# Hidden values split ahead of the next tile's norm, and ahead of its scale

## The edit

On ScalarE, `hidden_high` of this pair is issued ahead of `norm` of the next pair's second tile, no longer behind it. On VectorE, `hidden_low` is issued ahead of `acc_scales` of that tile, no longer behind it. Neither function is altered, and no other order.

```diff
@@ ScalarE, second phase, one step
                 if s.has(1):
                     first_row2(s.pair(1), ())
                     first_row_right2(s.pair(1), y_product_at(p, A12))
+                hidden_high(p, 2)
+                if s.has(1):
                     norm(s.tile(1, 1), s.acc(1, 1), (za_done, 2 * p + 6))
-                hidden_high(p, 2)
                 if s.has(1):
                     second_row2(s.pair(1), ((y_done, y_product_at(p, A22)),))
@@ VectorE, second phase, one step
                 if s.has(1):
                     pair_statistics(s, 1, 1)
                     y_low(s.pair(1), A11, y11[:])
+                hidden_low(p, 2)
+                if s.has(1):
                     acc_scales(s.tile(1, 1))
-                hidden_low(p, 2)
                 weighed_sum(s.acc(0, 1), s.tile(0, 1), 1, second_bank[:], (low_done, 4 * p + 3))
```

## The program it belongs to

```python
x = x + gnn(layernorm(x), edges, W, b)      # first phase and the gathers
z = layernorm(x)                            # second phase from here
base   = z @ base_W.T + base_b
shared = (z @ shared_A.T) @ shared_B.T      # rank 16
gate   = softmax(z @ router_W.T + router_b) # 6 experts, best 2 kept, renormalised
h      = z @ routed_A                       # 6 experts x rank 16
routed = sum_e gate_e * (h_e @ routed_B_e)
x = x + base + shared + routed
```

## Baseline

| what | value |
| --- | --- |
| median of 3 runs (lowest, highest) | 2184.48 us (2183.88, 2186.34) |
| the profiled execution, its span | 2182.27 us, 2180.5 us |
| TensorE busy | 1986.5 us (91%) |
| VectorE, ScalarE, GpSimd busy | 68%, 41%, 42% |
| TensorE busy from 1300 to 1500 us | 183.77 us of 200 |
| TensorE's granted clock in the five stretches of 200 us from 1100 to 2100 us | 0.95 to 0.98 |
| matmul of 128x512 with wr_hi and left_lo, mean of 1008 | 392 ns |
| TensorE waiting for the transposable hidden values (line 1522) from 1060 us on | 13.0 us, 7 times |

### One profiled run, no edit

One profiled execution on the slowest core, in us unless ns is written; L12 is line 12 of the kernel. 1 busy time (PEld: TensorE's weight loads), 2 busy tenths in 40 slices (PEclk: granted clock), 3 DMA queues, 4 the chain that ended last, 5 costly groups with the idle time before them and its releaser, 6 DMA issues.

```text
span 2180.5 us, 31608 instructions
## 1 busy us (share of the span) xinstructions
PE 1986.5 (91%) x9583; PEld 1627.0 (75%) x9583; DVE 1473.3 (68%) x3525; ACT 900.9 (41%) x1533; POOL 917.8 (42%) x954
## 2 busy tenths in 40 slices
PE   7999999999999999638999999999989999899999
PEld 6777777777778788426777787777777777777777
DVE  6878888787776666536666665666656666566665
ACT  4455555555555555423333333333333333333332
POOL 1703444444335200154555445454445444544540
PEclk9999999999999999868999999999999999999999
DMA  6524445454444443742333332333223323333321
GB/s 252 187 102 166 171 172 179 157 193 150 172 126 165 124 166 126 249 106 59 86 96 88 91 93 73 87 90 97 76 77 89 96 76 85 84 93 83 80 65 49
DMA packets 148959, 260.20 MB, mean 119 GB/s; under 512 B 56077, under 2 KB 75357, under 8 KB 148822
## 3 DMA queue, kind: packets, MB, share of 16 engines
q1 hardware_dynamic: 99478, 237.85, 30.4%
q0 software_dynamic: 49344, 20.85, 7.6%
HBM read 273.80 MB, written 129.74 MB: 185 GB/s over the span
## 4 chain that ended last, share of the span: by engine, by line
issue 51%; POOL 27%; PE 10%; DVE 5%; ACT 3%; DMA 2%; POOLq 1%; DVEq 0%; SPq 0%; ACTq 0%
POOL acc L828 14%; POOL piece L797 2%; POOL counted L764 2%; POOL pw L899 2%; POOL counts L778 2%; POOL xpw L706 2%; POOL tick_pool L681 2%; POOL slots L785 1%; DVE xn L1817 1%; PE bo L1488 1%; PE bo L1337 1%; PE bo L1490 1%; PE bo L1492 1%; PE bo L1339 1%; PE bo L1341 1%
## 5 line engine op out<-in xcount | busy, mean ns | idle before, releaser
L828 POOL DMA_INDIRECT acc<-h_rows,row_now x312 | 494.1, 1584 | 111.5 <-issue 111.2
L1348 PE MATMUL bo<-wr_hi,left_hi 128*128 128x512 f32 x1008 | 403.7, 401 | 17.5 <-issue 10.5
L1352 PE MATMUL bo<-wr_hi,left_lo 128*128 128x512 f32 x1008 | 394.9, 392 | 0.0
L1350 PE MATMUL bo<-wr_lo,left_hi 128*128 128x512 f32 x1008 | 394.6, 391 | 0.0
L706 POOL TENSOR_TENSOR xpw<-xpin,neg_half 128x1 f32<-128x1 f32 x79 | 72.7, 921 | 506.1 <-DVE xpin L1659 506.1
L1488 PE MATMUL bo<-wr_hi,sum_hi 128*128 128x512 f32 x624 | 252.0, 404 | 0.0
L1492 PE MATMUL bo<-wr_hi,sum_lo 128*128 128x512 f32 x624 | 246.0, 394 | 0.0
L1490 PE MATMUL bo<-wr_lo,sum_hi 128*128 128x512 f32 x624 | 245.8, 394 | 0.0
L1348 PEld LDWEIGHTS bo<-wr_hi,left_hi 128*128 128x128 f32 x1008 | 190.5, 189 | 67.7 <-issue 31.2
L899 POOL TENSOR_TENSOR pw<-pin,neg_half 128x1 f32<-128x1 f32 x79 | 75.0, 949 | 370.2 <-DVE pin L2034 370.0
L1352 PEld LDWEIGHTS bo<-wr_hi,left_lo 128*128 128x128 f32 x1008 | 190.2, 189 | 40.5
(11 more groups left out here) (229 smaller groups left out, 4373.5 us busy)
## 6 DMA issues: line engine op xcount, KB each, us to landing
xn<-x SPq DMA_DIRECT2D x79, 512.0 KB, 4.4
r_rows<-xn SPq DMA_DIRECT2D x79, 512.0 KB, 2.7
acc<-r_rows SPq DMA_DIRECT2D x79, 512.0 KB, 4.3
out<-acc SPq DMA_DIRECT2D x79, 512.0 KB, 3.1
h_rows<-hrow SPq DMA_DIRECT2D x144, 256.0 KB, 2.2
acc<-h_rows,row_now POOLq DMA_INDIRECT x312, 3.8
wr_raw<-w_t SPq DMA_DIRECT2D x16, 256.0 KB, 6.2
piece<-base_t SPq DMA_DIRECT2D x64, 64.0 KB, 4.2
```

The costliest lines, as they stand in the source:

```text
L828: nc.gpsimd.indirect_dma_start(to[:], None, h_dram, bass.IndirectOffsetOnAxis(ap=at, axis=0), bounds_check=NPAD - 1, oob_is_err=False, com ...
L1348: nc.tensor.matmul(ps, left_hi[n][:, k, :], wr_hi[n][:, k, :], start=False, stop=False, skip_group_check=True)
L1350: nc.tensor.matmul(ps, left_hi[n][:, k, :], wr_lo[n][:, k, :], start=False, stop=False, skip_group_check=True)
L1352: last = nc.tensor.matmul(ps, left_lo[n][:, k, :], wr_hi[n][:, k, :], start=False, stop=(k == 3), skip_group_check=True)
```

## Expected

TensorE was taken to bound the second phase. From 2184.5 us, 67 for the holes and 15 for the clock came off and 3 for growing waits went on: 2105 us, range 2085 to 2125.

## On the chip

The kernel now needs 4.6% less time.

| | before | after |
| --- | --- | --- |
| median of 4 runs each | 2185.41 us | 2082.82 us |
| lowest, highest | 2183.88, 2187.34 us | 2082.47, 2088.11 us |
| span of the profiled execution | 2180.5 us | 2081.3 us |

The kernel became faster by 102.6 us; the ratio of after to before is 0.9536 (95% interval 0.9518 to 0.9553). The forecast was 2105 us, with 2085 to 2125 us as its range: the right side, but about 22 us too little gain, and the measured time lies outside the range.

What follows compares the result with a forecast made beforehand.

Steps and rivals of the forecast that it cites:

- The main cause: Second phase, ahead of the first low-rank matmul: TensorE's wait for VectorE's low part, 67.1 us in 36 steps, goes.
- the norm would not suffer: ScalarE's norm, ordered later, keeps its start because it waited for its scale; its values are wanted at least 4 us later.
- the gain would not be eaten elsewhere: Against the rival that GpSimd's gathers lose slack and the norm's delayed scale reaches the transposes: 2192 us; slower, chance 0.02.
- waits that grow: In shorter steps, waits such as the transposition's for the hidden values, 13 us in 7 steps, grow: 3 us added back.
- the term for the holes: TensorE's idle time ahead of the first low-rank matmul goes: 36 x 1.86 = 67 us off its chain.
- the clock term: Second phase: half of about 30 us lost to TensorE's lowered clock is caused by the holes and comes back, 15 us.

## Looking back

### Why the prediction was right in direction and 22 us short

**The main cause was as forecast: TensorE no longer waits ahead of the first low-rank matmul.** Before, it stood 69.2 us in 38 steps of the second phase for the parts of the hidden values, because ScalarE made the high part only behind a norm, and that norm waited for the scale. Such a stretch without work is called a hole below. After the change these holes are gone. When the changed kernel was made to wait for the norm again at this place, with 31.1 us of idle time in 36 steps, it took 2131.1 us in place of 2082.8. With the order on ScalarE changed alone it took 2094.0 us and the wait was 3.7 us; the order on VectorE brought only the rest, about 10 us.

**That the norm would not suffer was right.** The forecast had the norm keep its start. In the step of the kernel after that was read it starts 2.26 us behind the transposition of the hidden values (3.10 before), and from 1060 us on no matmul waited for its values.

**That the gain would not be eaten elsewhere was right, but the forecast took 3 us off for waits that grow, and none of TensorE's grew.** The wait for the hidden values themselves stayed at 12.5 us (13.0 before). GpSimd's wait for the variance shrank from 327.4 to 219.8 us, so it still had slack. Five extra matmuls a step cost 44.8 us in the changed kernel, where their spacing makes 43.7: TensorE alone sets the steps of the second phase.

**First failed step: the term for the holes was 36 times their idle time of 1.86 us, 67 us, and it was 78.** A hole also breaks the overlap of matmuls. Those of 128x512 take 0.39 us but start 0.23 us apart; ahead of a hole the last one runs to its end, and the first one behind it is slower. In the two traces, from the start of the last matmul ahead of the low-rank ones to the start of the first of these, the 37 steps from 1060 us on have 81.6 us before and 8.6 after, a difference of 73.0 us where the idle time is 67.1; the slower first matmul adds 0.07 us in each of 36 steps. That is 5.9 + 2.5 = 8.4 us, and the sum had nothing for it. It also left out two steps ahead of 1060 us, whose holes of 1.06 and 1.12 us closed as well: 2.2 us of idle time and 0.5 of overlap. So the whole term is 69.2 + 8.9 = 78.1 us. The Trainium skill, TensorE: Matmul & The Clock Gate, in "Part 2: What happens when you issue a matmul", says that the drain of one matmul overlaps the fill of the next and that an isolated one can't hide its drain. By that page's latency of a single bf16 matmul at full clock, (398 + 512) / 2.4 = 379 ns, against its gap of 216 ns, an estimate is 0.16 us a hole. The trace agrees: 0.39 against 0.23 us.

**Second failed step: the clock term was put at 15 us, and it was about 22.** The forecast saw the half clock behind one hole and its absence behind another, and counted half of the 30 us that the second phase loses. By the granted clock the phase lost about 29 us (58.0 us at half clock from 1060 us on), and 22.1 of them went (13.9 us at half clock after). That the holes caused it was shown without the change: with five useless matmuls a step in the hole, the kernel before had 10.2 us at half clock and took 2161.8 us in place of 2188.4. The four stretches at half clock that the kernel after keeps each begin at the end of a wait of 1.8 to 2.0 us for the hidden values or within 1.4 us behind it; there are seven such waits, and the change did not touch them. The Trainium skill, TensorE: Matmul & The Clock Gate, in "HAM oscillation — how this bites in real kernels", describes waits for a transfer of about 3 to 5 us between bursts of matmuls, behind which the next burst starts at half rate. Here the trace shows the same behind shorter waits, with matmuls of 0.63 us in place of 0.39 behind a hole of 2.35 us.

**The account.** Idle time 69.2, broken overlap 8.9 and clock 22.1 make 100.2 us; the profiled spans differ by 99.2, and half of the time at the lower clock is a slightly high price. The medians differ by 102.6 us, 3.4 more than the profiled spans, as the profiled execution of before (2182.27 us) lay under its median (2185.41). The forecast of 2105 us lacked 8.9 us of overlap, 2.2 of idle time ahead of 1060 us, 7.1 of clock and 3 that nothing ate, 21.2 of the 22.2 us; the last us is within the spread of the runs. A range of 2085 to 2125 us left too little room on the fast side, since all the terms that were guessed or left out point there.

**What stays open.** VectorE's order brought 11.2 us by the medians and 9.7 by the spans, of which the traces show 9.0; the share that it would have without ScalarE's order can't be measured, as the engines would wait for each other in a circle. Why the clock did not fall behind every long hole was not tried.

### What to carry to other kernels

When an engine runs in program order, look at which instruction stands ahead of the one that the bottleneck waits for, and at what that one waits for in turn: here a copy that ScalarE could have made at 1309.5 started at 1313.2, behind a norm whose values nobody needed yet. A hole in TensorE's stream of 128x512 matmuls costs more than its idle time: in this kernel about 0.23 us of broken overlap each, and the half clock behind many of them, together 31 us on top of 69. Count both when a recurring hole is to be closed, and test whether TensorE is the only bound by adding a few matmuls to each step: if all are paid in full, nothing else has taken over.

### What the runs showed of the hardware that I had not expected

Work without use made a kernel faster: 190 extra matmuls in the holes took the time from 2188.4 to 2161.8 us, because the time at half clock fell from 58.0 to 10.2 us. The half clock did not follow a hole's length alone. In the kernel before, TensorE ran at full clock behind a hole of about 2.6 us near 1871 us, by the spacing of the matmuls behind it (six low-rank ones took 1.48 us), and at half clock behind one of about 1.8 us near 1283 us (the six took 2.24 us):

```profile
1282.77 0.47 PE L1528 MATMUL bo<-bl_hi,hs_hi 113*128 113x512 f32 x1 [1.82 <-DVE hs_lo L2106]
...
1283.73 0.63 PE L1528 MATMUL bo<-bl_hi,hs_hi 113*128 113x512 f32 x1
...
1871.03 0.47 PE L1528 MATMUL bo<-bl_hi,hs_hi 113*128 113x512 f32 x1 [2.58 <-DVE hs_lo L2106]
...
1871.81 0.40 PE L1528 MATMUL bo<-bl_hi,hs_hi 113*128 113x512 f32 x1
```

Still, none of the stretches at half clock from 1060 us on stood alone. The six traces of this case have 39 of them, not counting two that begin at the very end of a kernel, when TensorE is done. Each begins between 0.3 us ahead of the end of a TensorE wait and 1.7 us behind it, and that wait was 1.8 us or longer (1.78 at the shortest). In the changed kernel with a wait for the norm, whose 36 holes are 0.86 us on average, there were 23.9 us at half clock, not far over the 13.9 us without these holes; five of its seven stretches lie behind waits for the hidden values, and the other two behind two of the three longest of the 36 holes, 1.8 us each.
